# Second attention: norm arithmetic, two spreading copies and a small cosine chain move to GpSimd

## The chip, the cores and the metric

The kernel runs on one core of a Trainium2 chip. The core has five engines that run their own instruction lists and meet through semaphores: TensorE (PE in the profile, its weight loads PEld), VectorE (DVE), ScalarE (ACT), GpSimd (POOL) and SyncE (SP), which here starts the DMA transfers. The metric is the device time of one launch in microseconds (us); lower is better.

## The reference

The input x is 16 sequences of 512 tokens by 256 columns, float32. Four residual layers run one after the other: a sparse attention, a feed-forward layer with fp4 rounding, the second attention, and the feed-forward layer again. Each works on a layer norm of x. The change touches the second attention only. Cut to what matters there:

```python
x = x + attn_b(layernorm(x))          # input norm: no gain, no shift

def attn_b(x):                         # 8 heads of 32, NQ = 8
    Q, K, V = x @ Wq + bq, x @ Wk + bk, x @ Wv + bv        # per head
    qq, kq = Q @ Wc2q + bc2q, K @ Wc2q + bc2q              # 8 columns per head
    fid  = (qq @ kq.T) / (norm(qq) * norm(kq))             # inverse norms
    qw   = fid * (1 + 0.1 * sin(fid * pi))                 # cosine term
    aw   = 0.5 * qw + 0.5 * (Q @ K.T) / sqrt(32)
    attn = softmax(aw) @ V                                 # sums, inverse sums
    x1   = layernorm(x + attn @ Wo + bo) * g1 + beta1
    qm   = (x1 @ W1 + b1) @ Wm + bm                        # the middle: 8 columns
    qe   = tanh(qm) * cos(qm * pi / 4)
    ff   = (qe @ Wqo + bqo) @ W2 + b2
    return layernorm(x1 + ff) * g2 + beta2
```

## The kernel before

The second attention (`attention_b`, L1363) takes one sequence per step, with `TILES` = 4 tiles of 128 tokens on the 128 partitions. Each engine has a `body(s)` that `b_bodies` (L1354) calls for s = -2 to 16; the steps overlap three or four sequences: while step s computes the softmax of sequence s, it also prepares sequence s+1 and s+2 and finishes sequence s-1 and s-2. On TensorE, VectorE and ScalarE a step is written out by hand as 16 slots n of four places j.

- **Slots 0 to 7** hold the softmax of sequence s: a score matmul per head (L2007), VectorE's pass that adds the cosine term and takes the maximum (`total_max`, L1752), ScalarE's exponential (L1877), the turning of the probabilities on TensorE (L2016) with the moves out of PSUM by VectorE (L1758) and ScalarE (L1883), and the product with V (L2031).
- **Slots 8 to 15** hold the cosine term of sequence s+1: two dot matmuls (L1997), ScalarE's sine (L1870), and VectorE's product (`cosine_term`, L1744), 16 times. The score banks form a ring: the dots of one pair wait for the cosine term of the pair two places earlier.
- The table `B_JOBS` (L1318) puts 21 side jobs of TensorE at fixed places (n, j): B0 and N0 (squares and their sums), G0 (turning the spread inverse norms), R0 and R1 (turning the spread inverse sums), Q, K and V (projections), y0 and y1 (output projection), z0, z1, m0, t0, f0 and f1 (the middle), xT0 and xT1 (turning the normalised input). Each job's result is moved by VectorE or ScalarE at a place in their own `MOVES` tables.

No planner chooses an order; every engine runs its list strictly in the order written, and waits stand inside it. What the change touches:

- **VectorE**: `steady` (L1642) takes the statistics of a norm: four `bn_stats`, four `bn_aggr`, and two small instructions that give the negated mean and the variance plus epsilon. It runs at slot 9 for the input norm of sequence s+2, at slot 12 for the norm of x1 and at slot 13 for that of x2. `spread_norms` (L1733) copies the 64 inverse norms out to 512 columns at slot 4; `reciprocals` (L1760) inverts 16 sums and copies them out to 512 columns at slots 4 and 8; `middle` (L1670) and `middle_product` (L1686) are five instructions on 32 columns at slots 7 and 9.
- **GpSimd** (`body`, L1607): per step the inverse norms (L1572), the low part of the unit vectors (L1576), three times the inverse deviation and the shift (L1566, L1568), the gain and shift of the two later norms (L1587, L1589, L1598, L1600), and three row or residual additions (L1583, L1594, L1605).
- **ScalarE**: `standard` (L1847), four activations of 256 columns, applies a norm. It runs at slot 13 for the input norm, at slot 14 for x1 and at the last place of slot 15 for x2, between the sines and ahead of the next step's exponentials.
- **SyncE** loads the sequence for step s+2 into `xin`, places the unit vectors (L1521) and the stacked Q and K parts (L1530), stores the finished sequence and loads the residual.

At the last two steps parts of the following feed-forward layer's input stage (`front`, class `XFront`) stand inside the same lists.

Of the kernel before, what the change touches and what calls it, by code (L numbers as in the profile page):

```python
# [1374 lines left out]
def attention_b(nc, s_passed, ident, consts, w, u, kept, front, x_from, x_to):  # L1375
    ctx = ExitStack()
    with ctx:
# [92 lines left out]
        s_nrm1 = sem("normalised1_ready")  # L1470
        s_nrm2 = sem("normalised2_ready")
# [8 lines left out]
        s_standard = (s_xh, s_nrm1, s_nrm2)  # L1480
# [79 lines left out]
        def _(pool):  # L1560
            tt = pool.tensor_tensor

            def rstd_of(q, k):
                pool.wait_ge(s_var[k], q + 1)
                wait(pool, s_standard[k], TILES * q)
                tt(out=rstd[:, k, :], in0=vare[:, k, :], in1=consts[:, 0:TILES], op=ALU.pow).then_inc(s_rstd[k], 1)  # L1566
                pool.wait_ge(s_rstd[k], 2 * q + 1)
                tt(out=shift[:, k, :], in0=nmean[:, k, :], in1=rstd[:, k, :], op=ALU.mult).then_inc(s_rstd[k], 1)  # L1568
# [16 lines left out]
            def affine1(q):  # L1585
                pool.wait_ge(s_nrm1, 4 * q + 4)
                tt(out=x1[:], in0=x1[:], in1=row(G1), op=ALU.mult).then_inc(s_x1, 1)  # L1587
                pool.wait_ge(s_x1, 2 * q + 1)
                tt(out=x1[:], in0=x1[:], in1=row(BETA1), op=ALU.add).then_inc(s_x1, 1)  # L1589
# [6 lines left out]
            def affine2(q):  # L1596
                pool.wait_ge(s_nrm2, 4 * q + 4)
                tt(out=x2[:], in0=x2[:], in1=row(G2), op=ALU.mult).then_inc(s_x2, 1)  # L1598
                pool.wait_ge(s_x2, 2 * q + 1)
                tt(out=x2[:], in0=x2[:], in1=row(BETA2), op=ALU.add).then_inc(s_x2, 1)  # L1600
# [592 lines left out]
```

## Time and profile before

| | |
|---|---|
| Median of 3 runs | 3568.77 us (3567.9 to 3569.11) |
| Span of the profiled execution | 3544.7 us; the median lies 24.1 us above it |
| PE / DVE / ACT / POOL busy, whole span | 86% / 79% / 62% / 32% |
| Second attention, about 1639 to 3024 us | 1385 us, 39% of the span |
| PE / DVE / ACT / POOL busy, 1722 to 2929 us | 86% / 83% / 79% / 39% |

The span runs from the first to the last instruction of one profiled execution; the runs' time contains also what lies around it. Busy shares are means over stages with different limits, so the stage is read by windows and by the timeline: what an engine waited for is written behind its instruction in square brackets, with the idle time ahead of it. The lines carry the program's names without their buffer numbers, so that x1 and x2 both read b_x, and the inverse norms rn and their spread copy rn8 both read b_rn. "L1752 CUSTOM_DVE_ANT_0" is the score pass, "L1744 SCALAR_TENSOR_TENSOR" the cosine term.

### The profile page before, as it was taken

To read this page: it belongs to the slowest core of one execution; us is meant where nothing else is said; L and a number is where in the kernel's file an instruction comes from. 1 tells how busy PE (TensorE), PEld (TensorE's weight loads), DVE (VectorE), ACT (ScalarE), POOL (GpSimd) and SP (SyncE) were. 2 spreads that over 40 slices of the span, in tenths; PEclk is the share of its full clock that TensorE was granted. 3 is DMA by queue.
4 is the path that set the end of the run, shared out by engine and by line. 5 is a ranking of instruction groups with operands and counts; after the bars stand their busy time and mean duration, and the time that the engine had idled before them with its cause. 6 is when DMAs were issued, how large, how long until landed. Compare 5 with 4: busy or idle time off the path is not lost. (4 is left out here: it accounts for less than half of the span.)

```text
span 3544.7 us, 69866 instructions
## 1 busy us (share of the span) xinstructions
PE 3052.4 (86%) x23640; PEld 2351.6 (66%) x23640; DVE 2796.0 (79%) x7241; ACT 2188.0 (62%) x5392; POOL 1119.2 (32%) x665
## 2 busy tenths in 40 slices
PE   5898888988886999995888888888888886799998
PEld 3666666666655888884555556556555554788888
DVE  4777777767767999992788888888888886799997
ACT  3777777777762434441777878777777785344443
POOL 1000000000004555553124444433333343455554
PEclk9999999999996999997899989999999997899999
DMA  5354453534422000001344444344434443111000
GB/s 91 51 75 65 61 76 50 75 65 62 72 37 106 13 19 19 19 19 30 48 63 69 64 73 69 60 63 70 66 60 70 68 61 83 42 37 34 28 31 25
DMA packets 134180, 193.96 MB, mean 55 GB/s; under 512 B 15126, under 2 KB 81558, under 8 KB 133142
## 3 DMA queue, kind: packets, MB, share of 16 engines
q1 hardware_dynamic: 133830, 189.49, 31.3%
q8 instruction: 196, 3.21, 0.4%
q14 instruction: 154, 1.26, 0.2%
HBM read 45.65 MB, written 28.84 MB: 21 GB/s over the span
## 5 line engine op out<-in xcount | busy, mean ns | idle before, releaser
L436 ACT ACTIVATE a_probs<-a_probs,a_negmax 128x176 f32<-128x176 f32 (+4 forms) x1024 | 502.4, 491 | 261.0 <-DVE a_negmax L355 257.2
L355 DVE CUSTOM_DVE_ANT_0 a_probs<-a_mask,a_score 128x176 f32<-128x176 f32 (+4 forms) x1024 | 403.6, 399 | 254.5 <-PE a_score L511 116.6
L520 PE MATMUL a_turned<-ident,a_probs 128*128 128x128 f32 (+1 forms) x2176 | 405.2, 280 | 60.3 <-DVE a_pT L364 32.8
L1752 DVE CUSTOM_DVE_ANT_0 b_u<-b_u,b_score 128x512 f32<-128x512 f32 x512 | 340.3, 680 | 129.7 <-PE b_score L2007 128.3
L1877 ACT ACTIVATE b_u<-b_u,b_negmax 128x512 f32<-128x512 f32 x512 | 367.1, 717 | 107.0 <-DVE b_negmax L1752 105.4
L1281 PE MATMUL f_y_bank<-f_wdT,f_hqT 128*128 128x256 f32 x1536 | 357.0, 382 | 40.7 <-ACT f_hqT L1220 37.7
L1744 DVE SCALAR_TENSOR_TENSOR b_u<-b_u,b_score 128x1024 f32<-128x1024 f32 x256 | 309.6, 1214 | 92.1 <-ACT b_u L1870 89.6
L1870 ACT ACTIVATE b_u<-b_score 128x1024 f32<-128x1024 f32 x256 | 262.2, 1025 | 159.8 <-PE b_score L1997 159.3
L1281 PEld LDWEIGHTS f_y_bank<-f_wdT,f_hqT 128*128 128x128 f32 x1536 | 284.6, 190 | 89.6 <-issue 56.5
L2016 PE MATMUL b_turned<-ident,b_u 128*128 128x128 f32 x2048 | 318.1, 280 | 24.1 <-DVE b_pT L1758 18.9
L520 PEld LDWEIGHTS a_turned<-ident,a_probs 128*128 128x128 f32 (+1 forms) x2176 | 237.3, 134 | 136.1 <-ACT a_probs L436 61.5
L1213 ACT ACTIVATE f_h_mag<-f_hu 128x704 f32<-128x704 f32 x128 | 100.9, 789 | 341.8 <-POOL f_hu L1096 341.8
L2016 PEld LDWEIGHTS b_turned<-ident,b_u 128*128 128x128 f32 x2048 | 247.0, 144 | 95.6 <-issue 61.8
L1104 POOL TENSOR_TENSOR f_hq<-f_h_mark,f_nscale 128x704 f32<-128x704 f32 x128 | 177.7, 1388 | 404.4 <-DVE f_h_mark L1162 399.6
L290 POOL TENSOR_TENSOR a_rstd<-a_vare,consts 128x4 f32<-128x4 f32 x16 | 16.1, 1008 | 907.1 <-DVE a_vare L308 907.1
L2007 PE MATMUL b_score<-b_stack 96*128 96x512 f32 x512 | 270.9, 544 | 19.8 <-DVE b_u L1744 19.7
L1264 PE MATMUL f_gate<-f_wguT,f_xqT 128*128 128x352 f32 x1536 | 284.7, 335 | 0.0
L1264 PE MATMUL f_up<-f_wguT,f_xqT 128*128 128x352 f32 x1536 | 277.6, 330 | 0.0
L1264 PEld LDWEIGHTS f_gate<-f_wguT,f_xqT 128*128 128x128 f32 x1536 | 250.4, 193 | 0.1
L1264 PEld LDWEIGHTS f_up<-f_wguT,f_xqT 128*128 128x128 f32 x1536 | 244.8, 189 | 0.0
L364 DVE COPY a_pT<-a_turned 128x256 f32<-128x256 f32 (+3 forms) x512 | 223.5, 437 | 3.4 <-PE a_turned L520 1.2
L1997 PE MATMUL b_score<-b_units 96*128 96x512 f16 x512 | 159.1, 393 | 63.0 <-DVE b_u L1744 50.3
(237 smaller groups left out, 7037.0 us busy)
## 6 DMA issues: line engine op xcount, KB each, us to landing
b_stack<-b_part SPq DMA_DIRECT2D x192, 256.0 KB, 8.1
a_stack_q<-a_part SPq DMA_DIRECT2D x192, 128.0 KB, 4.5
a_wide_k<-a_part SPq DMA_DIRECT2D x96, 164.0 KB, 7.8
a_stack_k<-a_part SPq DMA_DIRECT2D x96, 128.0 KB, 4.6
xs<-in_x_dram SPq DMA_DIRECT2D x16, 512.0 KB, 10.6
x_before_b<-xs SPq DMA_DIRECT2D x16, 512.0 KB, 2.9
b_xin<-x_before_b SPq DMA_DIRECT2D x16, 512.0 KB, 12.3
b_xres<-x_before_b SPq DMA_DIRECT2D x16, 512.0 KB, 3.8
```

The lines of the kernel that those rows point to most:

```text
L355: dve.tensor_tensor_reduce(out=probs[:, n % 2, j, 0:keys(n)], in0=mask_of(n), in1=score[j][:, 0:keys(n)], scale=-1.0, scalar=3.0e38, op0=A ...
L364: dve.tensor_copy(pT[:, n % 2, j, 0:t, :], turned[0][:, 0:t, :]).then_inc(s_mv_v, 1)
L436: act.activation(probs[:, n % 2, j, 0:keys(n)], probs[:, n % 2, j, 0:keys(n)], ACT.Exp, bias=negmax[:, n, j:j + 1], scale=-1.0, accum_out= ...
L520: m = nc.tensor.transpose(turned[j % 2][0:rows, u, :], chunk(n, probs[:, n % 2, j, :], u), ident[:])
L1264: m = mm(dst[:, a, 0:HALF], xqT[:, i, k, t * P:(t + 1) * P], wguT[:, j, k, at:at + HALF], start=p == 0, stop=p == len(products) - 1)
L1281: m = mm(y_bank[:, 0:H], hqT[:, t % 2, c * P:(c + 1) * P], wdT[:, c, :], start=c == 0, stop=c == IC - 1)
L1744: dve.scalar_tensor_tensor(out=u[:, g, d, :], in0=u[:, g, d, :], scalar=10.0, in1=score[:, d, :], op0=ALU.add, op1=ALU.mult).then_inc(s_u, 1)
L1752: dve.tensor_tensor_reduce(out=u[:, n, j, :], in0=u[:, n, j, :], in1=score[:, j, :], scale=-0.05, scalar=3.0e38, op0=ALU.add, op1=ALU.min, ...
L1870: act.activation(u[:, g, d, :], score[:, d, :], ACT.Sin, scale=PI_IN).then_inc(s_sin, 1)
L1877: act.activation(u[:, n, j, :], u[:, n, j, :], ACT.Exp, bias=negmax[:, n, j:j + 1], scale=-1.0, accum_out=sums[:, c, t, j:j + 1]).then_inc ...
L2007: mm(score[:, j, :], stack[0:96, 0, c, j, t * P:(t + 1) * P], stack[0:96, 1, c, j, :], start=True, stop=True).then_inc(s_score, 1)
L2016: m = nc.tensor.transpose(turned[j % 2][:, t, :], u[:, n, j, t * P:(t + 1) * P], ident[:])
```

## The change

GpSimd takes over work of VectorE and ScalarE in the second attention.

- **Input norm.** VectorE no longer takes its statistics and ScalarE no longer applies it. GpSimd sums the 256 columns by halving (eight additions, `summed`), centres the loaded tile in place (`centre`), squares it, sums again by halving, and forms the inverse deviation (`variance`), and scales (`normalise`).
- **Norms of x1 and x2.** VectorE keeps `bn_stats` and `bn_aggr` and drops its two small instructions; GpSimd adds epsilon, forms the inverse deviation, subtracts and multiplies in four instructions (`applied`), and then gain and shift as before. ScalarE's `standard` is gone.
- **Spreading.** GpSimd copies the inverse norms and the inverse sums out to 512 columns (`spread_norms`, `spread_sums`).
- **Middle.** GpSimd runs the five small instructions.
- **Order on GpSimd.** The finishing of x2 and the residual of sequence s-1 stand at the end of the same step and no longer at the start of the next; in the last step the scaling for the feed-forward layer stands behind the middle.

```diff
 # GpSimd
 def rstd_of(q, k):
-    pool.wait_ge(s_var[k], q + 1)
-    wait(pool, s_standard[k], TILES * q)
+    pool.wait_ge(s_ln[k], 2 * TILES * (q + 1))
+    pool.tensor_scalar(out=vare[:, k, :], in0=mv[:, k, :, 1], scalar1=LN_EPS, scalar2=None,
+                       op0=ALU.add).then_inc(s_rstd[k], 1)
+    pool.wait_ge(s_rstd[k], 2 * q + 1)
     tt(out=rstd[:, k, :], in0=vare[:, k, :], in1=consts[:, 0:TILES], op=ALU.pow).then_inc(s_rstd[k], 1)
-    pool.wait_ge(s_rstd[k], 2 * q + 1)
-    tt(out=shift[:, k, :], in0=nmean[:, k, :], in1=rstd[:, k, :], op=ALU.mult).then_inc(s_rstd[k], 1)
+def summed(src, out, done):
+    width = H // 2
+    while width:
+        to = out.unsqueeze(2) if width == 1 else squares[:, :, 0:width]
+        tt(out=to, in0=src[:, :, 0:width], in1=src[:, :, width:2 * width], op=ALU.add).then_inc(s_ln[0], 1)
+        done += 1
+        pool.wait_ge(s_ln[0], done)
+        src, width = squares, width // 2
+    return done
+def centre(q):
+    pool.wait_ge(s_xin, 16 * q + 16)
+    done = summed(xin, nmean[:], B_LN_STEPS * q)
+    pool.tensor_scalar(out=nmean[:], in0=nmean[:], scalar1=-1.0 / H, scalar2=None,
+                       op0=ALU.mult).then_inc(s_ln[0], 1)
+    pool.wait_ge(s_ln[0], done + 1)
+    for t in range(TILES):
+        m = pool.tensor_scalar(out=xin[:, t, :], in0=xin[:, t, :], scalar1=nmean[:, t:t + 1], scalar2=None,
+                               op0=ALU.add)
+    m.then_inc(s_ln[0], 1)
+def variance(q):
+    done = B_LN_STEPS * q + 10
+    pool.wait_ge(s_ln[0], done)
+    tt(out=squares[:], in0=xin[:], in1=xin[:], op=ALU.mult).then_inc(s_ln[0], 1)
+    pool.wait_ge(s_ln[0], done + 1)
+    done = summed(squares, vare[:, 0, :], done + 1)
...
+    tt(out=rstd[:, 0, :], in0=vare[:, 0, :], in1=consts[:, 0:TILES], op=ALU.pow).then_inc(s_rstd[0], 1)
+def normalise(q):
+    pool.wait_ge(s_rstd[0], q + 1)
+    wait(pool, s_xr, q)
...
+    for t in range(TILES):
+        pool.tensor_scalar(out=xh[:, t, :], in0=xin[:, t, :], scalar1=rstd[:, 0, t:t + 1], scalar2=None,
+                           op0=ALU.mult).then_inc(s_xh, 1)
+def applied(x, q, k, gain, shift, done):
+    pool.wait_ge(s_rstd[k], 2 * q + 2)
+    for t in range(TILES):
+        m = pool.tensor_scalar(out=x[:, t, :], in0=x[:, t, :], scalar1=mv[:, k, t, 0:1],
+                               scalar2=rstd[:, k, t:t + 1], op0=ALU.subtract, op1=ALU.mult)
+    m.then_inc(done, 1)
+    pool.wait_ge(done, 3 * q + 1)
+    tt(out=x[:], in0=x[:], in1=row(gain), op=ALU.mult).then_inc(done, 1)
+    pool.wait_ge(done, 3 * q + 2)
+    tt(out=x[:], in0=x[:], in1=row(shift), op=ALU.add).then_inc(done, 1)
 def body(s):
-    if has(s - 2): affine2(s - 2); residual(s - 2)
-    if has(s + 1): inverse_norms(s)
-    if has(s - 1): add_row2(s - 1)
-    if has(s + 1): low_part(s + 1)
-    if has(s + 2): rstd_of(s + 2, 0)
-    if has(s + 1): add_row1(s)
-    if has(s): rstd_of(s, 1)
-    if s == SEQS - 1: front.pool_norm(pool, 0)
-    if s == SEQS: front.pool_scale(pool, 0)
-    if has(s - 1): rstd_of(s - 1, 2)
-    if has(s): affine1(s)
-    if s == SEQS - 1: front.pool_divide(pool, 0)
+    if has(s + 1): inverse_norms(s); spread_norms(s + 1)
+    if has(s): spread_sums(s, 0)
+    if has(s + 1): low_part(s + 1)
+    if has(s - 1): add_row2(s - 1)
+    if has(s + 2): centre(s + 2)
+    if has(s - 1): middle(s)
+    if has(s): spread_sums(s, 1)
+    if has(s - 1): middle_product(s - 1)
+    if s == SEQS: front.pool_scale(pool, 0)
+    if has(s + 2): variance(s + 2)
+    if has(s + 1): add_row1(s)
+    if has(s + 2): normalise(s + 2)
+    if has(s): rstd_of(s, 1)
+    if s == SEQS - 1: front.pool_norm(pool, 0)
+    if has(s): applied(x1, s, 1, G1, BETA1, s_x1)
+    if has(s - 1): rstd_of(s - 1, 2); applied(x2, s - 1, 2, G2, BETA2, s_x2); residual(s - 1)
+    if s == SEQS - 1: front.pool_divide(pool, 0)
 # VectorE
-if (n, j) == (4, 2) and has(s + 1): spread_norms(s + 1)
-if (n, j) == (7, 1) and has(s - 1): middle(s)
-if (n, j) == (9, 1) and has(s + 2): statistics(s + 2)
-if (n, j) == (9, 0) and has(s - 1): middle_product(s - 1)
 def reciprocals(s, c):
     dve.wait_ge(s_prob, 32 * s + 16 * c + 16)
+    wait(dve, s_rec, 2 * s + c)
     dve.reciprocal(out=inv_sums[:], in_=sums[:, c, :, :]).then_inc(s_inv, 1)
-    dve.wait_ge(s_inv, 2 * s + c + 1)
-    src = inv_sums[:].rearrange("p t h -> p (t h)").unsqueeze(2).to_broadcast([P, 4 * TILES, HD])
-    dve.tensor_copy(rec[:].rearrange("p t (h d) -> p (t h) d", d=HD), src).then_inc(s_rec, 1)
 # ScalarE
-if (n, j) == (13, 1) and has(s + 2): normalise(s + 2)
-if (n, j) == (14, 1) and has(s): normalise1(s)
-if (n, j) == (15, 3) and has(s - 1): normalise2(s - 1)
```

The list of `body` is shown with its conditions on one line each. `spread_norms`, `spread_sums`, `middle` and `middle_product` are the instructions of before with `pool` in place of `dve`; `spread_sums` waits for VectorE's reciprocal.

GpSimd from a step's inverse norms on, before (b_rn are the inverse norms, b_x2 the row addition, b_lo the low part, b_rstd and b_shift belong to the input norm):

```order
L1572 TENSOR_TENSOR b_rn<-b_n2,consts 128x64
L1594 TENSOR_TENSOR b_x2<-b_x1,b_rows 128x1024
L1576 TENSOR_TENSOR b_lo<-b_base,b_hi 128x512
L1566 TENSOR_TENSOR b_rstd<-b_vare,consts 128x4
L1568 TENSOR_TENSOR b_shift<-b_nmean,b_rstd 128x4
```

and in the changed kernel, where b_rn8 and b_rec are the spread norms and sums and b_squares<-b_xin is the first of the eight halving additions:

```order
L1627 TENSOR_TENSOR b_rn<-b_n2,consts 128x64
L1648 COPY b_rn8<-b_rn 128x512
L1657 COPY b_rec<-b_inv_sums 128x512
L1631 TENSOR_TENSOR b_lo<-b_base,b_hi 128x512
L1643 TENSOR_TENSOR b_x2<-b_x1,b_rows 128x1024
L1572 TENSOR_TENSOR b_squares<-b_xin 128x4x128
```

The two spreading copies now follow the inverse norms; the low part stands ahead of the row addition.

GpSimd from the residual's row addition (b_xr) to the next step's inverse norms, before:

```order
L1583 TENSOR_TENSOR b_xr<-b_xh,b_rows 128x1024
L1566 TENSOR_TENSOR b_rstd<-b_vare,consts 128x4
L1568 TENSOR_TENSOR b_shift<-b_nmean,b_rstd 128x4
L1566 TENSOR_TENSOR b_rstd<-b_vare,consts 128x4
L1568 TENSOR_TENSOR b_shift<-b_nmean,b_rstd 128x4
L1587 TENSOR_TENSOR b_x1<-b_x1,b_rows 128x1024
L1589 TENSOR_TENSOR b_x1<-b_x1,b_rows 128x1024
L1598 TENSOR_TENSOR b_x2<-b_x2,b_rows 128x1024
L1600 TENSOR_TENSOR b_x2<-b_x2,b_rows 128x1024
L1605 TENSOR_TENSOR b_xres<-b_x2,b_xres 128x1024
L1572 TENSOR_TENSOR b_rn<-b_n2,consts 128x64
```

and in the changed kernel, behind that addition:

```order
L1610 TENSOR_SCALAR b_xh<-b_xin,b_rstd 128x256 x4
L1562 TENSOR_SCALAR b_vare<-b_mv 128x4
L1565 TENSOR_TENSOR b_rstd<-b_vare,consts 128x4
L1617 TENSOR_SCALAR b_x1<-b_x1,b_mv,b_rstd 128x256 x4
L1621 TENSOR_TENSOR b_x1<-b_x1,b_rows 128x1024
L1623 TENSOR_TENSOR b_x1<-b_x1,b_rows 128x1024
L1562 TENSOR_SCALAR b_vare<-b_mv 128x4
L1565 TENSOR_TENSOR b_rstd<-b_vare,consts 128x4
L1617 TENSOR_SCALAR b_x2<-b_x2,b_mv,b_rstd 128x256 x4
L1621 TENSOR_TENSOR b_x2<-b_x2,b_rows 128x1024
L1623 TENSOR_TENSOR b_x2<-b_x2,b_rows 128x1024
L1683 TENSOR_TENSOR b_xres<-b_x2,b_xres 128x1024
```

The input norm's scaling, the two inverse deviations and the two `applied` chains now stand in one row between b_xr and the next inverse norms, with the x1 chain ahead of the inverse deviation of x2.

ScalarE from the first move of a V part in slot 13 on, before (b_u<-b_score are sines, b_part the Q and K parts, b_xT the turned input):

```order
L1833 ACTIVATE b_v<-b_turned1 128x512
L1870 ACTIVATE b_u<-b_score 128x1024
L1830 ACTIVATE b_part<-b_spare,b_bq 128x512
L1849 ACTIVATE b_x1<-b_x1,b_shift,b_rstd 128x256 x4
L1870 ACTIVATE b_u<-b_score 128x1024
L1830 ACTIVATE b_part<-b_turned0,b_bk 128x512
L1870 ACTIVATE b_u<-b_score 128x1024
L1824 ACTIVATE b_xT<-b_turned1 128x512
L1870 ACTIVATE b_u<-b_score 128x1024
L1824 ACTIVATE b_xT<-b_spare 128x512
L1849 ACTIVATE b_x2<-b_x2,b_shift,b_rstd 128x256 x4
L1877 ACT_TABLE_LOAD
```

and in the changed kernel, from that same kind of move on:

```order
L1875 ACTIVATE b_v<-b_turned1 128x512
L1894 ACTIVATE b_u<-b_score 128x1024
L1872 ACTIVATE b_part<-b_spare,b_bq 128x512
L1894 ACTIVATE b_u<-b_score 128x1024
L1872 ACTIVATE b_part<-b_turned0,b_bk 128x512
L1894 ACTIVATE b_u<-b_score 128x1024
L1866 ACTIVATE b_xT<-b_turned1 128x512
L1894 ACTIVATE b_u<-b_score 128x1024
L1866 ACTIVATE b_xT<-b_spare 128x512
L1901 ACT_TABLE_LOAD
```

The groups on b_x1 and b_x2 (and, just ahead, on b_xh) are gone; sines, parts and moves follow one another up to the table load.

## Rows read from the trace of the kernel before

**Rows 1.** Windows: length, PE, PEld, DVE, ACT, POOL busy, granted clock, DMA share, GB/s.

```profile
1722.00:2929.00 1207.00, 1042.81 (x8434) 710.61 (x8433) 997.24 (x2262) 950.07 (x1874) 465.41 (x217) 0.94 0.44 65
...
2009.00:2038.00 29.00, 23.37 (x91) 12.87 (x90) 26.41 (x53) 22.08 (x32) 10.74 (x9) 0.97 0.48 64
```

**Rows 2.** One line, the inverse norms: count, ns min/median/max, first and last start.

```profile
L1572 POOL TENSOR_TENSOR b_rn<-b_n,consts x16: 10518/10532/10538, 1659.9 to 2855.7; 128x64 f32<-128x64 f32 x16
```

**Rows 3.** The two spreading copies of VectorE, columns as in rows 2.

```profile
L1765 DVE COPY b_rec<-b_inv_sums x32: 426/427/1682, 1742.0 to 2961.5; 128x512 f32<-128x512 f32 x32
...
L1736 DVE COPY b_rn<-b_rn x16: 407/1600/1620, 1670.4 to 2867.2; 128x512 f32<-128x512 f32 x16
```

**Rows 4.** Timeline, slots 4 and 5: start us, length us, [idle before it, releaser].

```profile
2060.71 2.37 POOL L1594 TENSOR_TENSOR b_x<-b_x,b_rows 128x1024 f32<-128x1024 f32 x1
...
2061.76 1.61 DVE L1736 COPY b_rn<-b_rn 128x512 f32<-128x512 f32 x1
...
2061.99 0.63 PE L2016 MATMUL b_turned<-ident,b_u 128*128 128x128 f32 x4 [0.71 <-DVE b_pT L1758]
...
2063.52 0.63 PE L1952 MATMUL b_spare<-ident,b_rn 128*128 128x128 f32 x4 [0.90 <-DVE b_rn L1736]
```

**Rows 5.** Timeline, slot 7: VectorE's first middle instruction, ScalarE's next exponential.

```profile
1997.59 0.17 DVE L1675 TENSOR_SCALAR b_turns<-b_qm 128x32 f32<-128x32 f32 x1
...
1999.13 0.72 ACT L1877 ACTIVATE b_u<-b_u,b_negmax 128x512 f32<-128x512 f32 x1 [0.48 <-DVE b_negmax L1752]
```

**Rows 6.** Timeline, slots 9 and 14 of one step, VectorE and ScalarE.

```profile
2008.90 1.39 DVE L1645 BATCH_NORM_STATS2 b_stats<-b_xin 128x6 f32<-128x256 f32 x4
...
2011.01 1.21 DVE L1744 SCALAR_TENSOR_TENSOR b_u<-b_u,b_score 128x1024 f32<-128x1024 f32 x1
...
2030.57 2.07 ACT L1849 ACTIVATE b_x<-b_x,b_shift,b_rstd 128x256 f32<-128x256 f32 x4
...
2033.58 1.22 DVE L1744 SCALAR_TENSOR_TENSOR b_u<-b_u,b_score 128x1024 f32<-128x1024 f32 x1 [1.29 <-ACT b_u L1870]
```

**Rows 7.** Windows around a step's end, as in rows 1; then TensorE's timeline.

```profile
2033.00:2036.00 3.00, 0.61 (x2) 0.11 (x2) 2.42 (x3) 3.00 (x5) 2.92 (x2) 1.00 0.00 0
...
2039.00:2042.00 3.00, 3.00 (x6) 1.19 (x4) 1.47 (x6) 2.99 (x6) 2.88 (x2) 0.50 1.06 122
...
2038.85 3.62 PE L1944 MATMUL b_spare<-b_xT,b_wqk 128*128 128x512 f32 x4
```

**Rows 8.** Groups of GpSimd: count | busy us, mean ns of one | idle before.

```profile
L1568 POOL TENSOR_TENSOR b_shift<-b_nmean,b_rstd 128x4 f32<-128x4 f32 x48 | 9.7, 201 | 3.8
...
L1576 POOL TENSOR_TENSOR b_lo<-b_base,b_hi 128x512 f16<-128x512 f32 x16 | 18.6, 1164 | 73.9 <-ACT b_hi L1820 73.9
...
L1594 POOL TENSOR_TENSOR b_x<-b_x,b_rows 128x1024 f32<-128x1024 f32 x16 | 38.0, 2373 | 0.3
...
L1635 POOL MEMSET b_units<- 96x4096 f16 x2 | 7.0, 3508 | 8.7 <-POOLq L979 8.7
...
L1566 POOL TENSOR_TENSOR b_rstd<-b_vare,consts 128x4 f32<-128x4 f32 x48 | 48.7, 1015 | 460.3 <-DVE b_vare L1653 460.2
```

**Rows 9.** The score pass, columns as in rows 2; then VectorE's timeline.

```profile
L1752 DVE CUSTOM_DVE_ANT_0 b_u<-b_u,b_score x512: 668/679/690, 1720.4 to 2959.6; 128x512 f32<-128x512 f32 x171
...
2994.30 2.10 DVE L1675 TENSOR_SCALAR b_turns<-b_qm 128x32 f32<-128x32 f32 x1
```

**Rows 10.** Timeline of POOL: the addition after slot 11, the next inverse norms.

```profile
2020.61 2.36 POOL L1583 TENSOR_TENSOR b_xr<-b_xh,b_rows 128x1024 f32<-128x1024 f32 x1 [8.13 <-DVE b_x L1717]
...
2050.22 10.53 POOL L1572 TENSOR_TENSOR b_rn<-b_n,consts 128x64 f32<-128x64 f32 x1 [3.91 <-DVE b_n L1705]
```

**Rows 11.** Timeline, the start of the second attention: POOL and ScalarE.

```profile
1639.06 6.95 POOL L1635 MEMSET b_units<- 96x4096 f16 x2 [8.68 <-POOLq L979]
...
1647.45 2.07 ACT L1849 ACTIVATE b_xh<-b_xin,b_shift,b_rstd 128x256 f32<-128x256 f32 x4 [15.24 <-POOL b_shift L1568]
```

**Rows 12.** Timeline, the tail: POOL divides for the feed-forward layer that follows.

```profile
2985.56 1.93 POOL L915 TENSOR_TENSOR f_xu<-f_xh,f_x_inv 128x1024 f32<-128x1024 f32 x1
```

More of the change, by code:

```diff
@@ L1583, in add_row1 @@
                 tt(out=xr[:], in0=xh[:], in1=row(ROW1), op=ALU.add).then_inc(s_xr, 1)
[L1585 to L1589, printed above, removed]
             def add_row2(q):
-                pool.wait_ge(s_x1, 2 * q + 2)
+                pool.wait_ge(s_x1, 3 * q + 3)
@@ L1593, in add_row2, with spread_norms @@
                 wait(pool, s_add, q)
                 tt(out=x2[:], in0=x1[:], in1=row(ROW2), op=ALU.add).then_inc(s_row2, 1)
[L1596 to L1600, printed above, removed]
+            def spread_norms(q):
+                pool.wait_ge(s_rn, q + 1)
+                pool.tensor_copy(rn8[:].rearrange("p (b q h) -> p b q h", q=NQ, h=B_HEADS),
+                                 rn[:].rearrange("p (b h) -> p b h", h=B_HEADS).unsqueeze(2)
+                                 .to_broadcast([P, 2 * TILES, NQ, B_HEADS])).then_inc(s_rn8, 1)
@@ L1607, in body @@
             def body(s):
-                if has(s - 2):
-                    affine2(s - 2)
-                    residual(s - 2)
                 if has(s + 1):
                     inverse_norms(s)
+                    spread_norms(s + 1)
+                if has(s):
+                    spread_sums(s, 0)
+                if has(s + 1):
+                    low_part(s + 1)
                 if has(s - 1):
                     add_row2(s - 1)
-                if has(s + 1):
-                    low_part(s + 1)
                 if has(s + 2):
-                    rstd_of(s + 2, 0)
+                    centre(s + 2)
+                if has(s - 1):
+                    middle(s)
+                if has(s):
+                    spread_sums(s, 1)
+                if has(s - 1):
+                    middle_product(s - 1)
+                if s == SEQS:
+                    front.pool_scale(pool, 0)
+                if has(s + 2):
+                    variance(s + 2)
                 if has(s + 1):
                     add_row1(s)
+                if has(s + 2):
+                    normalise(s + 2)
                 if has(s):
@@ L1624, in body @@
                     front.pool_norm(pool, 0)
-                if s == SEQS:
-                    front.pool_scale(pool, 0)
+                if has(s):
+                    applied(x1, s, 1, G1, BETA1, s_x1)
                 if has(s - 1):
                     rstd_of(s - 1, 2)
-                if has(s):
-                    affine1(s)
+                    applied(x2, s - 1, 2, G2, BETA2, s_x2)
+                    residual(s - 1)
                 if s == SEQS - 1:
@@ L1781, in body @@
                             move_side(s, job)
-                        if (n, j) == (4, 2) and has(s + 1):
-                            spread_norms(s + 1)
                         if (n, j) in ((4, 1), (8, 1)) and has(s):
@@ L1787, in body @@
                             move_out(s, n // 8)
-                        if (n, j) == (7, 1) and has(s - 1):
-                            middle(s)
-                        if (n, j) == (9, 1) and has(s + 2):
-                            statistics(s + 2)
-                        if (n, j) == (9, 0) and has(s - 1):
-                            middle_product(s - 1)
                         if (n, j) == (12, 0) and has(s):
@@ L1896, in body @@
                             move_turned(s, n - 1, j + 1)
-                        if (n, j) == (15, 3) and has(s - 1):
-                            normalise2(s - 1)
                         job = MOVES.get((n, j))
```

96 lines of the change are left out of this document (36 added, 60 removed).

## The prediction

> **What bounds the kernel now.** I read the windows first. Over fifteen steps of the second attention TensorE is busy 1043 of 1207 us, VectorE 997, ScalarE 950, GpSimd 465 [rows 1]. No engine is full, so the sum is made from waits and not from shares. The step is the mean distance of the inverse norms, which run once per step: 1659.9 to 2855.7 over 15 distances, 79.7 us [rows 2]. Then the timelines, slot by slot, show which wait ends last.
>
> In **slots 4 and 5** VectorE is late. Its two spreading copies can take 0.41 and 0.43 us, but one of them takes 1.6 in most steps [rows 3]: it lies beside GpSimd's row addition and ends with it (1.61 us to 2063.37, the addition to 2063.08) [rows 4]. TensorE waits 0.71 us for a move behind that and 0.90 us for the spread norms [rows 4]. In **slot 7** ScalarE waits 0.48 us for a maximum that stands behind the middle's small instructions on VectorE [rows 5]. In **slots 9 to 15** VectorE is nearly full, 26.4 of 29 us, where TensorE has 23.4 and ScalarE 22.1 [rows 1]. The statistics of the input norm hold it from 2008.90 to 2011.01, and at slot 14 ScalarE's group of four norm activations (2.07 us) delays a sine, for which VectorE then waits 1.29 us [rows 6]. At the **step's end** TensorE is busy 0.61 of 3 us at a granted clock of 1.00 (the 2.4 GHz level), and three microseconds later it is full at 0.50 (1.2 GHz); the four matmuls of B0 take 3.62 us there [rows 7].
>
> **What it takes away, per full step.** *Slots 4 and 5:* VectorE loses both copies; the two waits of TensorE go, 0.71 + 0.90 = **1.6 us**. What is late next is GpSimd's own copy, priced below. *Slot 7:* **0.5 us**. *Slots 8 to 15:* VectorE loses 2.11 of statistics, two small instructions of about 0.25 each, one copy of 0.34 beyond its cover and the middle's product, together 3 us of a stretch in which it has 2.6 idle [rows 1, 6]. The chain dots, sine, cosine term is a ring, so I followed it with these pieces and ScalarE's group taken out: it ends **2.8 us** earlier. ScalarE's last group, on x2, I count at nothing: the cold matmuls of B0 cover it [rows 7]. The sum is 4.9 us a step; fifteen steps give 73.5. The first partial step has the same statistics and group on its path, 3.0; the last one about 0.5.
>
> **What it adds on GpSimd.** Two-input operations: 0.20 us for 4 elements a partition, 1.16 for 512, 2.37 for 1024, and 0.08 between dependent ones (3.8 us idle over 48) [rows 8]. The eight halving additions (512 down to 4) lie on that line: 3.75 + 8 x 0.08 = 4.4 us. A square is 2.45, an inverse deviation 1.02 + 0.08 [rows 8]. One shape is not in the trace: a one-input instruction of 256 columns with a scalar per partition, 16 of them a step. Call it c. From below, the memset writes 4096 elements in 3.51 us, so 256 take 0.22; from above, a quarter of the two-input 1024 is 0.59 [rows 8]. I take c = 0.45, nearer to the latter because it reads as well as writes. A copy of 512 lies between 0.44 (memset) and 1.16; I take 0.8. GpSimd's step is then about 49 + 16c = 56 us of some 75: it is not full, so its deadlines decide.
>
> The Trainium skill ("GPSIMD Engine Reference", § Engine selection) says that two-input elementwise work is about twice as slow there as on VectorE and one-input work roughly at line rate. By that c would be nearer 0.3, an estimate, and the startup below about 1.2 us cheaper; no row of the trace before shows it.
>
> *The tightest deadline* lies between the row addition after y1 and the next inverse norms, 2020.61 to 2050.22, 29.6 us [rows 10], of which the faster slots leave 28.0. There stand row addition, scaling, two inverse deviations, two `applied` chains and the residual: 17.4 + 12c = 22.8 us. The slack is 5.2. *The spread norms* come 10.53 + 0.08 + 0.8 = 11.4 us after the inverse norms' start. G0 started 13.3 after it; without the two waits of 0.71 and 0.90 us TensorE wants it after 11.7, so the slack is 0.3 us, and a copy at its upper price of 1.16 would cost 0.1 a step [rows 4, 10]. If these covers are gone, each microsecond late costs a microsecond per step. GpSimd's wait for the reciprocal has the low part and the row addition queued behind it; both have more than 3 us to spare. The spread sums of the second half and the middle stand behind `centre` and have 1.9 and about 4 us, by the same prices.
>
> **What it adds at the ends.** The first input norm was covered before: ScalarE's scaling ran at 1647.45 for 2.07 us, right behind GpSimd's memset, which ends at 1646.0 [rows 11]. Now everything follows that memset: `centre` 4.4 + 0.3 + 4c = 6.6, `variance` 2.45 + 4.4 + 1.4 = 8.2, scaling 1.8: ready at 1662.6 in place of 1649.5. Nothing else is there to do, so this is **+13.1 us** (11.5 to 14.5 with c from 0.22 to 0.59). At the tail, GpSimd's division for the feed-forward layer ran at 2985.56 [rows 12]; it now waits behind both `applied` chains and the residual, to 2995 or later. VectorE's rounding follows it, and there the middle's first instruction was itself blocked for 2.10 us at 2994.30 [rows 9]. I take **+2** (0 to +5).
>
> **Sum.** -73.5 - 3.0 - 0.5 + 13.1 + 2 = -61.9. The profiled span 3544.7 becomes 3482.8; the median of the runs lies 24.1 us above the span, so the time is **3507 us**.
>
> **Rivals.**
> *A, the forecast, 3507:* waits go as summed. Its own range is 3485 to 3530: 1.5 us a step either way. Chance 0.46.
> *B, the clock stays up at the step's end.* TensorE's pause before the next step is what precedes the fall to 0.50 [rows 7]. If the shorter ring and ScalarE's missing last group close it, B0 takes 1.8 in place of 3.6 us and the matmuls behind it save half a microsecond: 2.3 a step, 15 x 2.3 = 34.5: 3472. For it: 2.07 us of ScalarE leave exactly there. Against it: TensorE has 2.4 idle of 3 us, and the last cosine terms and exponentials still have to come before it goes on. Chance 0.21.
> *C, only part of slots 8 to 15 is gained.* There ScalarE and TensorE have 22 and 23 of 29 us; when VectorE is 3 us lighter, the ring may hang on a sine or a dot, or the slots' other jobs. With 1.2 of the 2.8 and nothing in slot 7, it is 2.8 a step: 15 x 2.1 = 31.5 less, 3539. Chance 0.20.
> The Trainium skill ("Perfetto Trace Analysis", § Optimizing Scalar/DVE Operations) speaks against the change: GpSimd's only port is VectorE's second pair, so moving work between these two might not help. The copies of 1.6 us beside the row addition agree with the first half of that [rows 3, 4]; but the score pass, one operand in PSUM, stays within 668 to 690 ns however GpSimd is occupied [rows 9], and nearly all that VectorE keeps in the steps is of that kind. By the rule taken broadly the time would be that of C.
> *D, slower: GpSimd becomes the bound between y1 and the next inverse norms.* 17.4 + 12c exceeds 28.0 + 2.0 from c = 1.05 on; from about c = 1.35 the overrun, 15 x 12 x 0.3 = 54 us, with the longer startup (8c) takes the whole gain. At c = 1.7 it is 15 x 7.8 + 10 = 127 us more than A: 3634. For it: this shape is in no row, and GpSimd's pow needs 10.5 us for 64 elements [rows 2], so an operation can be far off the line. Against: adding, scaling and the memset all lie near it. Chance 0.08.
> *E, no difference:* gains of C with 1 us a step lost at G0 or R1 and a dear startup, -2.8 - 13 + 15 over the launch: about 3568. Chance 0.05.
>
> The range that leaves out at most 2 in 10 runs from B's low side to C's high side, 3460 to 3560. A measurement of this kernel tells about 0.2% (7 us) from no change. Faster by more: A, B and C with nearly all their weight, 0.83; within: E and the edge of C, 0.06; slower: D and the upper part of the unknown costs, 0.11.
>
> **What the profile after would show.** Right: the copies gone from VectorE and no wait for the spread norms ahead of G0's matmuls; a 256-column instruction of GpSimd at 0.3 to 0.6 us; the first scaled input at about 1662; idle time of GpSimd still ahead of each step's inverse norms, and their distance at about 75 us; VectorE in slots 9 to 15 no longer waiting a microsecond for a sine. B shows as a granted clock near 1 behind the step's end and B0 near 1.8 us. C shows as VectorE's idle time in slots 8 to 15 grown while the distance shrinks by less than 4. The forecast is wrong if c is over 1, if inverse norms follow GpSimd's work without idle time, or if TensorE waits for GpSimd at G0, R1 or xT0.

## The result, and the profile after

In the first set of runs the changed kernel took 3554.76 us (median of 6, 3552.79 to 3558.29), the kernel before 3568.62; the ratio is 0.9971, 95% interval 0.996 to 0.9983. In a second set of runs (e9 below) they took 3556.34 (3554.36 to 3562.84) and 3556.33: ratio 1.0006, 0.9996 to 1.0015. So the change is worth 0.3% in the one set and nothing in the other. The forecast was 3507 with a range to 3560: the time lies inside the range by luck, since the range's upper end stood for rival C, and the gain of 62 us did not come. All three things that the prediction named as signs of being wrong are there: c is over 1 on average, in 13 of 16 steps the inverse norms follow GpSimd's work without idle time, and TensorE waits for GpSimd at G0.

The windows of the changed kernel's profile, columns as in [rows 1]:

```profile
1722.00:2929.00 1207.00, 1065.59 (x8508) 734.27 (x8512) 940.62 (x1970) 882.75 (x1724) 880.33 (x811) 0.93 0.45 67
...
2071.00:2074.00 3.00, 0.60 (x5) 0.40 (x6) 1.61 (x5) 1.95 (x6) 2.94 (x3) 0.95 0.01 3
2074.00:2076.00 2.00, 2.00 (x9) 1.75 (x9) 0.33 (x1) 0.00 (x0) 0.37 (x1) 0.50 0.03 8
2076.00:2078.00 2.00, 2.00 (x36) 1.42 (x35) 0.96 (x3) 1.63 (x4) 0.00 (x0) 0.73 0.00 0
```

Against [rows 1] VectorE falls from 997 to 941 us, ScalarE from 950 to 883, GpSimd rises from 465 to 880: the work has moved. The other three rows are slots 4 and 5 of one step: TensorE is busy 0.60 of 3 us, then full at a granted clock of 0.50 (the 1.2 GHz level).

The inverse norms of the changed kernel (answers to [rows 2]), and GpSimd's groups in the second attention:

```profile
L1627 POOL TENSOR_TENSOR b_rn<-b_n,consts x16: 10536/10543/10554, 1679.7 to 2858.5; 128x64 f32<-128x64 f32 x16
```

```profile
L1617 POOL TENSOR_SCALAR b_x<-b_x,b_mv,b_rstd 128x256 f32<-128x256 f32 x128 | 154.7, 1221 | 3.3
...
L1610 POOL TENSOR_SCALAR b_xh<-b_xin,b_rstd 128x256 f32<-128x256 f32 x64 | 58.3, 926 | 2.6 <-POOL b_xr L1638 2.4 <-issue 0.2
L1586 POOL TENSOR_SCALAR b_xin<-b_xin,b_nmean 128x256 f32<-128x256 f32 x64 | 58.3, 927 | 1.6
...
L1594 POOL TENSOR_TENSOR b_squares<-b_xin 128x1024 f32<-128x1024 f32 x16 | 30.3, 1892 | 0.2
...
L1648 POOL COPY b_rn<-b_rn 128x512 f32<-128x512 f32 x16 | 9.7, 609 | 1.0
```

The step is (2858.5 - 1679.7) / 15 = 78.6 us, 1.1 under that of [rows 2] and not 4.9. (The first two distances are short, before all parts of a step run; the expectations' 79.4 is the mean of the other thirteen.) The first inverse norms stand 19.8 us later (3.8 of it had come about before the second attention began). The instruction on 256 columns, c, takes 0.93 us with one operation and 1.22 with two; I had 0.45, and 0.59 as the upper bound. The copies take 0.61, under the 0.8 taken.

GpSimd's timeline from the row addition after y1 to the next inverse norms and the spread copy, and TensorE's G0 in the same step (start, length, idle before it):

```profile
2031.58 2.35 POOL L1638 TENSOR_TENSOR b_xr<-b_xh,b_rows 128x1024 f32<-128x1024 f32 x1 [6.00 <-DVE b_x L1776]
2034.11 3.65 POOL L1610 TENSOR_SCALAR b_xh<-b_xin,b_rstd 128x256 f32<-128x256 f32 x4 [0.17 <-POOL b_xr L1638]
...
2039.30 4.83 POOL L1617 TENSOR_SCALAR b_x<-b_x,b_mv,b_rstd 128x256 f32<-128x256 f32 x4
...
2060.27 2.38 POOL L1683 TENSOR_TENSOR b_xres<-b_x,b_xres 128x1024 f32<-128x1024 f32 x1
2062.60 10.54 POOL L1627 TENSOR_TENSOR b_rn<-b_n,consts 128x64 f32<-128x64 f32 x1
2073.21 0.61 POOL L1648 COPY b_rn<-b_rn 128x512 f32<-128x512 f32 x1
```

```profile
2059.29 0.22 DVE L1764 TENSOR_SCALAR b_n<-b_spare 128x64 f32<-128x64 f32 x1
```

```profile
2073.97 1.08 PE L1970 MATMUL b_spare<-ident,b_rn 128*128 128x128 f32 x4 [2.40 <-POOL b_rn L1648]
```

```profile
1996.10 0.63 PE L1970 MATMUL b_spare<-ident,b_rn 128*128 128x128 f32 x4 [2.21 <-POOL b_rn L1648]
```

```profile
1996.74:1998.74 2.00, 2.00 (x39) 1.50 (x38) 1.30 (x3) 1.30 (x4) 0.00 (x0) 1.00 0.00 0
```

The last two fences are G0 of the step before that one, and a window behind it. From 2031.58 to 2062.60 GpSimd waits for nothing but its own instructions: 31.0 us, where the formula with the measured 4 x 0.91 + 4 x 1.21 + 4 x 1.21 gives 17.4 + 13.3 = 30.7. VectorE had delivered the squared norms at 2059.51, so the inverse norms start 3.1 us late, the copy ends late, and TensorE waits 2.40 us at G0 (25.4 us in 11 steps, 2.3 on average). At nine of these eleven waits the clock falls to 0.50. At two it stays up, as at 1996.10; these two steps take 77.9 us, where the median of the thirteen is 79.5.

At the start and in the tail (answers to [rows 11, 12]; GpSimd, TensorE and VectorE):

```profile
1642.84 6.96 POOL L1725 MEMSET b_units<- 96x4096 f16 x2 [8.68 <-POOLq L979]
...
1665.73 3.63 POOL L1610 TENSOR_SCALAR b_xh<-b_xin,b_rstd 128x256 f32<-128x256 f32 x4
...
2997.07 1.93 POOL L915 TENSOR_TENSOR f_xu<-f_xh,f_x_inv 128x1024 f32<-128x1024 f32 x1
```

```profile
3006.09 1.01 PE L1997 MATMUL b_turned<-ident,b_qe 128*8 128x128 f32 x4 [15.04 <-POOL b_qe L1678]
```

The memset starts 3.8 us later than in [rows 11] and the first scaled input is ready at 1669.36 in place of 1649.52: 16.1 us are the change's. The division stands 11.5 us later than in [rows 12], and TensorE then waits 15.0 us for the middle's product, where it waited 8.4 for VectorE's.

### The profile page after: what moved, and what is told of

It reads as the page before. It is cut to its first block and busy times, and to the rows that moved or that the text cites. A ratio compares the mean times of both kernels' runs of the same rounds, so it can differ in the third digit from the quotient of the medians.

```text
span 3553.6 us, 69965 instructions
## 1 busy us (share of the span) xinstructions
PE 3055.0 (86%) x23640; PEld 2363.6 (67%) x23640; DVE 2717.3 (76%) x6889; ACT 2094.2 (59%) x5200; POOL 1587.7 (45%) x1337
## 5 line engine op out<-in xcount | busy, mean ns | idle before, releaser
L290 POOL TENSOR_TENSOR a_rstd<-a_vare,consts 128x4 f32<-128x4 f32 x16 | 16.1, 1008 | 907.1 <-DVE a_vare L308 907.0
L511 PE MATMUL a_score<-a_stack_k,a_stack_q 112*128 112x512 f32 (+3 forms) x512 | 207.6, 417 | 1.8 <-DVE a_negmax L355 1.8
```

## The experiments

Theory: GpSimd is late at each step's inverse norms because c is twice what I took; TensorE's wait for that costs more than its length, since the clock falls behind it; the gains summed in the forecast are there underneath. Rivals: the gains never existed, or the step hangs on the score ring or on ScalarE. Where no other is named, edits are to the changed kernel. The sets' medians of the kernel before were 3555.13 (e1 to e4), 3557.02 (e5 to e8) and 3556.33 (e9, e10).

**e1, the kernel before again.** 

> The kernel before, unchanged. Its profiled execution (span 3544.7 us) lies 24 us under the median of its timed runs, while the changed kernel's profiled execution (span 3553.6) lies within 2 us of its own median. Theory 1: the 24 us are not work around the span; the profiled execution was a quicker one of the same kernel, and a new profile has a span about 1.8 us under its own time, most likely near 3566. Then the two traces show where 20 us come and go. Theory 2: with this kernel 24 us really lie outside the span: a new profile has a span near 3545 and a time near 3569.

Measured: 3556.56 us, runs from 3548.71 to 3565.89; profiled span 3556.0 in an execution of 3557.83. Theory 1 holds in that 1.8 us lie outside a span; its guess of a span near 3566 does not. By the 1.8 us the profile that the forecast used ran in about 3546.5 us, an estimate. Of 46 later runs of this kernel only one was quicker (3542.18), and only one lies among the 3563 to 3569 of the first set: a short execution was set against six long ones, and why those were long no run shows. The granted clock goes with the time: of these runs the one of span 3564.1 has a mean of 0.938, that of 3546.9 has 0.947. Windows, then TensorE's waits, at slots 4 and 5 of two steps of this profile:

```profile
1904.00:1907.00 3.00, 2.46 (x42) 2.05 (x43) 3.00 (x9) 1.97 (x6) 0.11 (x1) 1.00 0.00 0
1907.00:1910.00 3.00, 3.00 (x23) 2.57 (x23) 2.93 (x9) 3.00 (x8) 1.17 (x1) 1.00 0.06 14
...
1983.00:1986.00 3.00, 1.11 (x10) 1.02 (x10) 3.00 (x8) 1.46 (x4) 0.38 (x1) 1.00 0.00 0
1986.00:1989.00 3.00, 3.00 (x39) 2.13 (x38) 2.22 (x6) 3.00 (x8) 0.00 (x0) 0.57 0.02 5
```

```profile
1903.02 0.63 PE L2016 MATMUL b_turned<-ident,b_u 128*128 128x128 f32 x4 [0.69 <-DVE b_pT L1758]
1904.54 0.63 PE L1952 MATMUL b_spare<-ident,b_rn 128*128 128x128 f32 x4 [0.89 <-DVE b_rn L1736]
```

```profile
1985.01 0.63 PE L2016 MATMUL b_turned<-ident,b_u 128*128 128x128 f32 x4 [1.89 <-DVE b_pT L1758]
```

In the first step the row addition met the copy of the norms: two waits with work between them, and the clock stays at 1.00; that step takes 79.3 us. In the second it met the copy of the sums: one wait of 1.89 us, TensorE is busy 1.11 of 3 us, and the clock falls to 0.57; that step takes 83.6 us (it loses the clock once more later on).

The kind of wait does not decide this, though. Another step of this profile with the two waits, then a step of the profile of before with the one:

```profile
2065.92 0.63 PE L2016 MATMUL b_turned<-ident,b_u 128*128 128x128 f32 x4 [0.70 <-DVE b_pT L1758]
2067.44 0.63 PE L1952 MATMUL b_spare<-ident,b_rn 128*128 128x128 f32 x4 [0.89 <-DVE b_rn L1736]
```

```profile
2067.00:2070.00 3.00, 2.56 (x29) 2.12 (x33) 3.00 (x9) 2.07 (x6) 0.01 (x1) 0.73 0.02 5
```

```profile
1983.43 0.63 PE L2016 MATMUL b_turned<-ident,b_u 128*128 128x128 f32 x4 [1.94 <-DVE b_pT L1758]
```

```profile
1985.00:1988.00 3.00, 3.00 (x49) 2.57 (x47) 2.84 (x7) 2.96 (x8) 0.44 (x1) 1.00 0.00 0
```

With the same two waits the clock falls in four steps of e1, which take 81.6 to 82.0 us, and stays up in others, which take 79.2 to 79.5. With the one wait it stays up in three of four steps of the profile of before (81.2 to 81.5) and falls in all three of e1 (83.6 to 83.7). So e1's profile is longer because seven of its steps lose the clock there, against two, at about 2.4 us each with what the clock loses later in the same step; it has one step fewer of the second kind, not more. What decides it stays open.

**e2, gain and shift of x2 left out** (4.9 us less on GpSimd ahead of the inverse norms).

```diff
+                if k == 2:
+                    m.then_inc(done, 3)
+                    return
```

> The changed kernel without gain and shift of the second of the two later norms on GpSimd, 4.9 us less per step in the row that ends at the next inverse norms (this part of the computation is left out). Theory 1: GpSimd's lateness at those inverse norms is what ate the gain, and each late G0 costs TensorE its wait of 2.4 us and about 1.6 us more at a granted clock of 0.5: the wait goes, the step falls from 79.4 to about 75.4 us, thirteen steps give 50 us, so about 3505. Theory 2, only the wait counts: 13 x 2.4 = 31, about 3524. Theory 3, the step is held by the score ring or ScalarE and not by GpSimd: within 8 us of 3555.

Measured: 3486.03 (3482.47 to 3486.67), ratio to the kernel before 0.9812 (0.9794 to 0.9831).

```profile
L1630 POOL TENSOR_TENSOR b_rn<-b_n,consts x16: 10537/10545/10555, 1678.0 to 2801.0; 128x64 f32<-128x64 f32 x16
```

The step is 1123.0 / 15 = 74.9 us, 4.8 under [rows 2]: the forecast's 4.9 a step in number. The time is 19 us below theory 1's 3505: it counted thirteen steps of 4 us, where fifteen distances give 55, and left out the tail, from which these instructions go as well (165.5 us from the last inverse norms to the feed-forward layer's first matmul, where the changed kernel takes 173.4).

TensorE's wait for the cosine term between 1810 and 2776 us (total, times, longest), in the kernel before and here, and one of B0's groups here:

```profile
PE b_score L1997 <- DVE b_u L1744: 32.6, 26, 2.1
```

```profile
PE b_score L2018 <- DVE b_u L1799: 10.0, 12, 0.8
```

```profile
2265.62 1.88 PE L1965 MATMUL b_spare<-b_xT,b_wqk 128*128 128x512 f32 x4
```

**e3, the first sequence's input norm on VectorE and ScalarE as before** (`centre`, `variance` and `normalise` from the second sequence on).

```diff
-                if has(s + 2):
+                if s == -2:
+                    first_scales()
+                elif has(s + 2):
                     centre(s + 2)
...
```

> The changed kernel with the input norm of the first sequence alone taken by VectorE and ScalarE as before. Theory 1: the first scaled input is ready about 16 us earlier and nothing covers it, so the whole launch moves by 16: about 3539. Theory 2: the later steps, tied to GpSimd, take part of it back because the first sequences now arrive while GpSimd is busy: 3545 to 3552.

Measured: 3538.78 (3536.56 to 3539.88), ratio 0.9955 (0.994 to 0.9969): 16.4 us under the kernel before of its set, with which e9 puts the changed kernel level. Theory 1.

**e4, the kernel before with the two spreading copies alone on GpSimd.**

```diff
                     inverse_norms(s)
+                    spread_norms(s + 1)
+                if has(s):
+                    spread_sums(s, 0)
                 if has(s - 1):
                     add_row2(s - 1)
...
+                if has(s):
+                    spread_sums(s, 1)
                 if has(s + 2):
                     rstd_of(s + 2, 0)
...
```

> The kernel before with only the two spreading copies moved to GpSimd. Theory 1: the waits of 0.71 and 0.90 us in slots 4 and 5 go, 1.6 us in each of 15 steps: 24 us under the kernel before (about 3544 against 3568). Theory 2: GpSimd's copy of 0.61 us behind inverse norms of 10.5 us, and the row addition behind it, keep TensorE waiting at G0: less than 10 us. Theory 3: the cold matmuls that follow a wait come back too: 35 us or more.

Measured: 3519.12 (3517.41 to 3521.08), ratio 0.9908 (0.9889 to 0.9926): 36 us (26 to 39 by the interval), nearest to theory 3. The step is (2830.6 - 1659.9) / 15 = 78.0. That is 2.3 under e1's 80.3 and 1.7 under the 79.7 of [rows 2]: 1.6 for the waits, and beside a usual execution the rest, which fits the steps that lost the clock there.

**e5, the residual addition moved behind the next step's spread sums.**

```diff
                     applied(x2, s - 1, 2, G2, BETA2, s_x2)
-                    residual(s - 1)
...
                     spread_sums(s, 0)
+                if has(s - 2):
+                    residual(s - 2)
...
```

> The changed kernel with one instruction moved on GpSimd: the residual addition (2.38 us) of a finished sequence stands behind the next step's spread sums, where GpSimd waits 3.9 us for the low part, and no longer ahead of the next inverse norms. Theory 1 (GpSimd is 3.1 us late at the inverse norms, TensorE waits 2.4 us at G0, and that pause brings the granted clock to 0.5 for the matmuls behind it): G0's wait falls to about 0.1 us, the clock stays up there, the step falls from 79.4 to 75.5, about 3502 to 3510. Theory 2 (only the wait): the step falls by 2.3, about 3525. Theory 3 (the residual delays something else, the store or the next row addition): no gain.

Measured: 3501.06 (3499.04 to 3504.39), ratio 0.9848 (0.9821 to 0.9874): theory 1. G0, and the windows around it:

```profile
2064.22 0.63 PE L1972 MATMUL b_spare<-ident,b_rn 128*128 128x128 f32 x4
```

```profile
2064.00:2066.00 2.00, 2.00 (x32) 1.59 (x34) 2.00 (x8) 2.00 (x6) 2.00 (x3) 1.00 0.05 12
2066.00:2068.00 2.00, 2.00 (x31) 1.66 (x24) 1.42 (x4) 1.49 (x5) 1.51 (x2) 1.00 0.00 0
```

No wait in this step, the clock at 1.00, G0 in 0.63 in place of 1.08 us; five steps between 1810 and 2776 us still wait, 0.8 us at most and 3.1 in all. The step is (2808.4 - 1678.8) / 15 = 75.3. One instruction of 2.38 us, moved into a pause, is worth 55 us.

**e6, centring and scaling as one two-input instruction each**, with the scalar read at stride zero.

```diff
...
-                for t in range(TILES):
-                    pool.tensor_scalar(out=xh[:, t, :], in0=xin[:, t, :], scalar1=rstd[:, 0, t:t + 1], scalar2=None,
-                                       op0=ALU.mult).then_inc(s_xh, 1)
+                tt(out=xh[:], in0=xin[:], in1=rstd[:, 0, :].unsqueeze(2).to_broadcast([P, TILES, H]),
+                   op=ALU.mult).then_inc(s_xh, TILES)
```

> The changed kernel with centring and scaling of the input norm as one two-input instruction of 1024 columns each, the scalar read with a stride of zero, in place of four one-input instructions of 256 columns. Theory 1 (the one-input form with a scalar per partition is dear, 0.93 us, and the two-input form costs 2.37 whatever its second operand): each group falls from 3.65 to 2.37 us; at startup 2.6 us are saved; ahead of the inverse norms 1.28 of the 3.1 us, so TensorE still waits about 1.1 at G0 and pauses less: step 77 to 78.3, about 3520 to 3537. Theory 2 (an operand of stride zero is itself dear): the groups stay at 3.6 us or more and the time at 3555.

Measured: 3506.71 (3506.23 to 3507.51), ratio 0.9866 (0.9844 to 0.9888).

```profile
L1607 POOL TENSOR_TENSOR b_xh<-b_xin,b_rstd 128x1024 f32<-128x1024 f32 x16 | 30.3, 1893 | 3.4 <-issue 3.3
```

Theory 1 had the direction and missed the size: the two-input form takes 1.89 us and not 2.37, so 1.76 are saved ahead of the inverse norms; G0 waits in four steps, 0.5 to 1.3 us, and the step is (2811.2 - 1672.4) / 15 = 75.9. A row of the kernel before has this form already: the division in [rows 12], whose second operand has stride zero too, takes 1.93 us.

**e7, the scaling of x2 back on ScalarE.**

```diff
+                if has(s - 1):
+                    rstd_of(s - 1, 2)
+                    shift_of2(s - 1)
                 if has(s):
                     applied(x1, s, 1, G1, BETA1, s_x1)
                 if has(s - 1):
-                    rstd_of(s - 1, 2)
-                    applied(x2, s - 1, 2, G2, BETA2, s_x2)
+                    affine2(s - 1)
                     residual(s - 1)
...
```

> The changed kernel with the scaling of x2 given back to ScalarE at its old place, the last of slot 15, and GpSimd forming its shift: 4.4 us less on GpSimd ahead of the inverse norms, a group of 2.07 us more on ScalarE. Theory 1 (ScalarE's last group lay behind B0's cold matmuls and cost nothing): step about 75.2, tail about 3 us shorter, 3555 - 14 x 4.2 - 3, about 3493. Theory 2 (the group delays the next step's first exponentials): step 77 or more, 3515 to 3525.

Measured: 3499.93 (3498.43 to 3501.5), ratio 0.9846 (0.9824 to 0.9869): nearer to theory 1. The step is 75.5, about 0.6 above e2's. GpSimd has 0.5 us a step more to do here than in e2, so at most 0.6 comes from ScalarE's last group: it was nearly covered.

**e8, the edits of e3, e5 and e6 together.**

> The changed kernel with the first sequence's norm on VectorE and ScalarE, the residual moved behind the spread sums and the two broadcast forms, together. Theory 1: startup -16, G0's wait gone with about 0.6 us to spare, step 75.1: 3555 - 16 - 14 x 4.3, about 3479, and steady over its runs. Theory 2: with GpSimd in time another wait takes over (R1, the score ring) and the step stays above 77: 3505 or more.

Measured: 3478.53 (3476.47 to 3481.15), ratio 0.9787 (0.9764 to 0.9809): theory 1, a step of 74.8, no wait for GpSimd at G0 in the full steps, and the quickest version here.

**e9, the changed kernel again.** 

> The changed kernel, unchanged, beside the kernel before on this chip. The kernel before had medians of 3555 to 3557 in the two sets of runs behind its first 3568.6, so the comparison of the change depends on which executions of the kernel before it met. Theory 1: the changed kernel's time is set by GpSimd's own row, which does not depend on the granted clock, so it comes out near 3555 again with a narrow spread, equal within 0.2% to the kernel before in this set. Theory 2: the sets differ by chip for both kernels alike: 3540 to 3545, again 0.3 to 0.4% under the kernel before.

Measured: 3556.34, ratio 1.0006 (0.9996 to 1.0015): theory 1.

**e10, e8 with the two spreading copies back on VectorE.**

```diff
                     inverse_norms(s)
-                    spread_norms(s + 1)
-                if has(s):
-                    spread_sums(s, 0)
...
+                        if (n, j) == (4, 2) and has(s + 1):
+                            spread_norms(s + 1)
...
```

> The quickest version so far (first norm as before, late residual, two broadcast forms; 3478.5 us) with the two spreading copies given back to VectorE. Theory 1: the parts of the change add; the copies alone were worth 36 us on the kernel before, so 3478.5 + 36, about 3515. Theory 2: VectorE, relieved of the input norm's statistics, has room for the copies, and only their blocking by GpSimd is left: 3490 to 3500. Theory 3: GpSimd is now busy almost all the time, so a copy of VectorE's is blocked more often than before: 3530 or more.

Measured: 3536.82 (3532.87 to 3539.5), ratio 0.9948 (0.9932 to 0.9965): theory 3. VectorE's copies there (answer to [rows 3]):

```profile
L1827 DVE COPY b_rec<-b_inv_sums x32: 426/1674/2647, 1742.6 to 2938.7; 128x512 f32<-128x512 f32 x32
```

```profile
L1798 DVE COPY b_rn<-b_rn x16: 410/1378/1614, 1671.6 to 2846.3; 128x512 f32<-128x512 f32 x16
```

The median copy of the sums takes 1.67 us where it took 0.43; that of the norms takes 1.38 where it took 1.60. The same part is worth 36 us on the kernel before and 58 on the fuller GpSimd.

## Why the prediction was wrong, by its steps

- **The step that failed: c.** "I take c = 0.45, nearer to the latter because it reads as well as writes." Measured 0.93 and 1.22, on average 1.11 over the three groups that count. Both bounds were taken from instructions of another form, and the range between them was taken for a range of c; the row of the two-input addition was no upper end. (The other estimate there, 0.3 by the rule for one-input work, is further off still for this form; the copies, 0.61 for 512 columns, lie nearer to it.) What followed from c was right: the row between y1 and the inverse norms as the tightest deadline, its length 17.4 + 12c, and its 28 us, of which 27.9 were there (2031.58 to 2059.51). Rival D, with a chance of 0.08, named the mechanism that came.
- **The point at which it turns was misplaced as well.** D sets 17.4 + 12c against 28.0 + 2.0, and the prediction gives no row for the 2.0. Of the 3.1 us late, 0.7 cost TensorE nothing, so the slack ends at 28.6 us, c of about 0.93, and not at 1.05; by D's own sum c = 1.11 would be 0.7 us late and not 3.1.
- **The clock was left out of the price of being late.** "Each microsecond late costs a microsecond per step." That part held, but a wait at G0 can also cost the clock, which the forecast put at nothing there. In the changed kernel the two steps that kept it are 1.6 us shorter than the median of 79.5. In e6 the median step is 76.2, 3.3 less for 1.76 us of GpSimd's row; in e5 it is 75.4, 4.1 less for 2.38: in both the microseconds taken off and 1.5 to 1.7 beside them. GpSimd has no idle time ahead of the inverse norms there either, so its row still sets those steps.
- **What it takes away held in number.** 4.9 us a step was forecast; e2 has 4.8 against the profile of before, and e8 reaches the same step by other edits. Beside that same profile the copies are worth 1.7 (e4), near the 1.6 summed. In slots 8 to 15 TensorE's wait for the cosine term ahead of the dots falls by about 1.9 us a step (32.6 to 10.0 between 1810 and 2776), where 2.8 were summed. Two other waits did not go in that stretch: VectorE's for a sine (48.7 us before, 50.3 in e2), against the sign that the prediction gave, and ScalarE's for a maximum (80.9 and 81.9), so that the 0.5 of slot 7 is not seen. That the terms meet the number is in part luck; how the rest divides no experiment separates.
- **Rival B came in part and gave little.** In e2 B0 takes 1.88 us in five steps, where the kernel before has 3.4 to 3.6. Such a step mostly takes 73.5 us, but one of 76.7 follows; the mean of the pair, 75.1, is near that of the steps with a slow B0 (75.3).
- **Rival E's sum is wrong:** it takes C's 2.8 us a step once. From C's 3539, a microsecond a step lost leads to 3554. The time measured is near this by chance, for what E leaves out of the gain came (e2).
- **Startup:** +13.1 forecast, 16.1 in the traces, 16.4 in e3. The mechanism held; two groups of four at 3.63 in place of 1.8 are 3.7 us more, the square at 1.89 a little less.
- **Tail:** +2 forecast. From the last inverse norms to the feed-forward layer's first matmul it is 173.4 against 168.9 us: +4.5, with eight of these instructions ahead of the division.
- **The sum's base failed.** "The median of the runs lies 24.1 us above the span" was read as work around the span. e1 shows 1.8 us; the rest lies between one short execution and the long ones of the first set. The forecast span, 3482.8, should have gone over to a time of 3485, so the time was missed by 70 us and not by 48.
- **The copies' rule.** The Trainium skill ("SBUF — State Buffer", § Who interferes with whom) says that a copy on VectorE can enter a two-port mode in which it and GpSimd block each other, whoever issues first holding the shared pair, and that an instruction with at most one SBUF input outside those modes does not contend. The traces agree on both: the copies take 0.41 to 0.43 us or, beside GpSimd, 1.4 to 2.6 (e10), and the score pass keeps its 0.68 there. So what VectorE kept was not slowed, and rival C's 2.8 a step did not come (4.8 in e2). The prediction's broad rule, that moving work between these two engines might not help, does not describe the copies: moving them alone gained 36 us (e4).

Put together, against the profile of before: 15 x 4.8 = 72 us of gain, less 15 x 3.7 = 55.5 for lateness (78.6 - 74.9), less 16 at the start and 4.5 in the tail, is a loss of 4; the two profiles differ by 8.9, of which 3.8 arose ahead of the second attention. Against an execution of before like e1's, with its step of 80.3, the gain in the steps is 9 us more, so the loss of 4 becomes a gain of 5: within what the sets show, 0 to 14.

## What to carry to other kernels

A cost that no row shows has no upper bound in rows of another form; ask at which cost the forecast turns, and if that point lies at about twice the guess, as here, give the rival that much more chance. When work goes to an engine with idle time, look at the row between its last input and its next deadline, not at its share: GpSimd was 73% busy and late. And a wait of TensorE is priced with the clock that may fall behind it: here that was 1.6 to 2.4 us a step, and moving one 2.4-us instruction into a pause returned 3.3. Waits of the same length left the clock up in some steps and not in others, so price it from many steps and not from one.

## What the runs showed that was not expected

- On GpSimd a one-input instruction on 256 columns with a scalar per partition takes 0.93 us, or 1.22 with two operations; the two-input form on 1024 columns with that scalar at stride zero takes 1.89. Four of the former are twice as dear as one of the latter.
- A two-input instruction of 1024 columns on GpSimd takes 2.37 us with two separate operands and 1.89 where the second is the same tile (the square) or has stride zero (e6). Stride zero alone does not settle it: `f_xq` of the feed-forward layer has that form too and takes 1.93 to 2.46 us, mostly 2.45.
- The kernel before varies from 3542 to 3569 us between executions, and with its mean granted clock (0.951 at 3542, 0.938 at 3566). Which of two copies the row addition blocks decides whether TensorE's wait is split, but not whether the clock falls; steps with the same waits differ by about 2.4 us.
